# Last graph attention with exponential factors kept in the node rows and operands in PSUM, experts in groups of 4, 4, 4, 4, 4, 3, 2 tiles

## The diff under test

The preparation bounds the scores and writes, instead of the score alone, two exponentials per head into each row, beside the score, and a one after each head's 32 values, so that a row has 288 numbers (264 before). In the attention an edge's weight is the larger of two products of a row's factor and a node's factor; the running maximum, the exponentials and the rescaling per pass are gone, and VectorE's small operands lie in PSUM. All eight weighted rows of a pass are added by TensorE into one bank per tile, where VectorE had added them in pairs before. The loops stand inside a loop over bands of scores; with these inputs the count that the bound gives is small. The expert groups are cut anew and their steps placed anew. In every preparation with a normalisation the first group's products come before the second group's transposes. The core of the diff:

```diff
+                def raises(i):
+
+                    if i == 0:
+                        act.wait_ge(edges_in, 1)
+                    act.wait_ge(taken, (i + 1) * U)
+                    act.activation(turn_rows(i, VW, VW + H), turn_rows(i, PW, PW + H), ACT.Exp, bias=edge[:, 0:1])
+                    act.activation(turn_rows(i, VW + H, PW), turn_rows(i, PW, PW + H), ACT.Exp, bias=edge[:, 1:2], scale=SLOPE).then_inc(raised, 1)
...
+                    if i == 0 and norm:
+                        products(0)
+                        transposes(1)
+                        continue
...
-    G, ADDED = 4, SLOTS // 2
-    SIZES = (1,) + (G,) * ((c.NT - 1) // G)
+    G = 4
+    SIZES = (G,) * 5 + (3, 2)
...
-        p = ps[:, 7, 0:(SLOTS + 1) * H].rearrange("p (s h) -> p s h", h=H)
+        q = ps[:, 7, 0:2 * SLOTS * H].rearrange("p (s w) -> p s w", w=2 * H)
+        p = ps[:, 7, 2 * SLOTS * H:3 * SLOTS * H].rearrange("p (s h) -> p s h", h=H)
+        flat = ps[:, 7, 3 * SLOTS * H:3 * SLOTS * H + D]
+        mine = ps[:, 7, 3 * SLOTS * H + D:3 * SLOTS * H + D + 2 * H]
...
-            attend(0, [], [])
+            last = len(SIZES) - 1
+            for t in range(G):
+                attend(t, [], [])
             for j in range(G):
-                attend(1 + j, pair(2 * j, 0, 1, 0), pair(2 * j + 1, 0, 1, 0))
-            for j in range(G):
-                attend(1 + G + j, pair(2 * j, 1, G, 1), pair(2 * j + 1, 1, G, 1))
-            last = len(SIZES) - 1
-            with eng.Fori(3, last + 1) as i:
+                attend(G + j, pair(2 * j, 0, G, 0), pair(2 * j + 1, 0, G, 0))
+            with eng.Fori(1, G) as i:
                 for j in range(G):
-                    attend((i - 1) * G + (j + 1), pair(2 * j, i - 1, G, G), pair(2 * j + 1, i - 1, G, G))
-            for k in range(4):
-                steps([(8 + k, last - 1, G), (k, last, G)])
-            steps([(k, last, G) for k in range(4, 12)])
-
-        first_of = lambda g, size: 0 if size == 1 else (g - 1) * G + 1
+                    attend((i + 1) * G + j, pair(2 * j, i, G, G), pair(2 * j + 1, i, G, G))
+            fifth = lambda *places: [x for place in places for x in pair(place, 4, G, G)]
+            sixth = lambda *places: [x for place in places for x in pair(place, 5, 3, G)]
+            attend(20, fifth(0), fifth(1, 2))
+            attend(21, fifth(3, 4), fifth(5))
+            attend(22, fifth(6), fifth(7))
+            attend(23, sixth(0, 1), sixth(2, 3))
+            attend(24, sixth(4, 5, 6, 7) + [(8, 5, 3)], [])
+            steps([(0, last, 2), (9, 5, 3), (1, last, 2), (10, 5, 3), (2, last, 2), (11, 5, 3), (3, last, 2)])
+            steps([(k, last, 2) for k in range(4, 12)])
...
-                def weights(o):
-
-                    act.wait_ge(shifted, 1)
-                    act.sem_clear(shifted)
-                    act.activation(older_of(o), d[:, SLOTS, :], ACT.Exp).then_inc(aged, 1)
-                    act.wait_ge(released, 1)
-                    act.sem_clear(released)
-                    act.activation(p, d[:, :, :], ACT.Exp).then_inc(exped, 1)
-
-                def older_totals(t, o):
-
-                    act.wait_ge(aged, 1)
-                    act.sem_clear(aged)
-                    when(act, c, summed, o + t + 2)
-                    for k in range(H):
-                        ins = act.activation(weighed_rows(o)[:, SLOTS, k, :], totals(o - 1)[:, k * (DH + 1):(k + 1) * (DH + 1)],
-                                             ACT.Copy, scale=older_of(o)[:, k:k + 1])
-                    ins.then_inc(scaled, 1)
...
+                    act.activation(factors[:, :, :], factors[:, :, :], ACT.Exp).then_inc(raised, 1)
...
+                def sums(t, o, opening, closing):
                     when(pe, c, valued, o + t + 1)
-                    rows_now = weighed_rows(o)
-                    for k in range(ADDED):
-                        ins = pe.matmul(totals(o), c.ident[:, :], rows_now[:, k, :, :].rearrange("p h d -> p (h d)"),
-                                        start=(k == 0), stop=opening and k == ADDED - 1)
-                    if not opening:
-
-                        when(pe, c, scaled, o)
-                        ins = pe.matmul(totals(o), c.ident[:, :], rows_now[:, SLOTS, :, :].rearrange("p h d -> p (h d)"),
-                                        start=False, stop=True)
+                    rows_now = weighed_rows(o + t)
+                    for k in range(SLOTS):
+                        ins = pe.matmul(totals(t), c.ident[:, :], rows_now[:, k, :, :].rearrange("p h d -> p (h d)"),
+                                        start=opening and k == 0, stop=closing and k == SLOTS - 1, skip_group_check=True)
                     ins.then_inc(summed, 1)
...
+                def weights_of(t, o, row):
 
                     when(dve, c, arrived, o + 1)
-                    er = c.er[:, bass.ds(t * 8, H)].unsqueeze(1).broadcast_to([P, SLOTS, H])
-                    ch(dve.tensor_tensor(e[:, 0:SLOTS, :], buffer(o)[:, :, D:RW], er, ALU.add))
+                    ch(dve.tensor_tensor(q[:, :, :], buffer(o)[:, :, VW:PW], mine.unsqueeze(1).broadcast_to([P, SLOTS, 2 * H]), ALU.mult))
+                    ch(dve.tensor_reduce(p[:, :, :], q.rearrange("p s (a h) -> p s h a", a=2), AX, ALU.max))
                     if row is not None:
-                        ch(dve.tensor_tensor(e[:, 0:SLOTS, :], e[:, 0:SLOTS, :], mask_of(masks, row, H), ALU.add))
-                    ch(dve.scalar_tensor_tensor(e[:, 0:SLOTS, :], e[:, 0:SLOTS, :], SLOPE, e[:, 0:SLOTS, :], ALU.mult, ALU.max))
-                    ch(dve.tensor_reduce(top[:, :], e[:, :, :].rearrange("p s h -> p h s"), AX, ALU.max))
-                    if not opening:
-                        dve.wait_ge(exped, 1)
-                        dve.sem_clear(exped)
-                    ch(dve.tensor_tensor(d[:, :, :], e[:, :, :], top[:, :].unsqueeze(1).broadcast_to([P, SLOTS + 1, H]), ALU.subtract))
-                    dve.sem_inc(shifted, 1)
-                    ch.add(dve.tensor_copy(e[:, SLOTS, :], top[:, :]))
-
-                def values_of(t, o, closing, shared=False):
-
-                    rows_now = weighed_rows(o)
-                    if closing is not None:
-                        dve.wait_ge(exped, closing)
-                        dve.sem_clear(exped)
-                    weight = p[:, 0:SLOTS, :]
+                        ch(dve.tensor_tensor(p[:, :, :], p[:, :, :], mask_of(masks, row, H), ALU.mult))
+
+                def values_of(t, o, shared=False):
+
+                    rows_now = weighed_rows(o + t)
                     when(dve, c, summed, o + t + 1)
-                    ch.add(dve.tensor_copy(rows_now[:, 0:SLOTS, :, DH], weight))
-                    ch.add(dve.tensor_tensor(rows_now[:, 0:SLOTS, :, 0:DH], buffer(o)[:, :, 0:D].rearrange("p s (h d) -> p s h d", h=H),
-                                             weight.unsqueeze(3).broadcast_to([P, SLOTS, H, DH]), ALU.mult))
-                    ch.join()
-                    dve.sem_inc(released, 1)
+                    ch(dve.tensor_tensor(rows_now, buffer(o)[:, :, 0:VW].rearrange("p s (h d) -> p s h d", h=H),
+                                         p[:, :, :].unsqueeze(3).broadcast_to([P, SLOTS, H, DH + 1]), ALU.mult))
                     if not shared:
                         dve.sem_inc(freed, 1)
-                    ch(dve.tensor_tensor(rows_now[:, 0:SLOTS - ADDED, :, :], rows_now[:, 0:SLOTS - ADDED, :, :], rows_now[:, ADDED:SLOTS, :, :], ALU.add))
                     dve.sem_inc(valued, 1)
...
                 def tile(t, begins, ends, at):
+                    first, last = begins // SLOTS, ends // SLOTS
                     ch.restart()
-                    ch(dve.memset(e[:, SLOTS, :], START))
-                    first, last = begins // SLOTS, ends // SLOTS
-                    scores_of(t, first, begins % SLOTS, True)
-                    scores_of(t, first + 1, None, False)
-                    values_of(t, first, None)
+                    ch(dve.tensor_copy(mine, factors[:, bass.ds(t, 1), :].rearrange("p o h -> p (o h)")))
+                    weights_of(t, first, begins % SLOTS)
+                    values_of(t, first)
+                    at(0)
+                    with dve.Fori(first + 1, last) as o:
+                        ch.restart()
+                        weights_of(t, o, None)
+                        values_of(t, o)
                     ch.restart()
-                    at(0)
-                    with dve.Fori(first + 2, last) as o:
-                        ch.restart()
-                        scores_of(t, o, None, False)
-                        values_of(t, o - 1, None)
+                    weights_of(t, last, SLOTS + ends % SLOTS)
+                    values_of(t, last, shared=True)
+                    at(1)
                     ch.restart()
-                    scores_of(t, last, SLOTS + ends % SLOTS, False)
-                    values_of(t, last - 1, None)
```

(154 more changed lines are left out.)

183 lines of the change are left out of this document (128 added, 55 removed).

## The computation

```python
h = jnp.einsum('nf,fhd->nhd', x, W)
a_src = jnp.sum(h * att_src, axis=-1)
a_dst = jnp.sum(h * att_dst, axis=-1)
e = jax.nn.leaky_relu(a_src[src] + a_dst[dst], NEG_SLOPE)
e_max = jax.ops.segment_max(e, dst, num_segments=N)
e_exp = jnp.exp(e - e_max[dst])
denom = jax.ops.segment_sum(e_exp, dst, num_segments=N)
alpha = e_exp / (denom[dst] + 1e-16)
out = jax.ops.segment_sum(h[src] * alpha[:, :, None], dst, num_segments=N)
return jax.nn.relu(out.reshape(N, -1) + bias)
...
for e in range(E):
    h = jax.nn.gelu(tokens @ w1[e] + b1[e], approximate=False)
    out = out + combine[:, e:e + 1] * (h @ w2[e] + b2[e])
```

## Baseline

| | before |
|---|---|
| time, median of 3 runs | 5001.35 us (5001.05 to 5002.32) |
| span of the profiled execution | 5004.7 us |
| PE busy | 3154.4 us (63%) |
| VectorE (DVE) busy | 3072.0 us (61%) |
| ScalarE (ACT) busy | 1801.8 us (36%) |
| POOL busy | 1953.4 us (39%) |
| DMA, mean over the span | 100 GB/s |

### One profiled run, no edit

One profiled execution on the slowest core, in us unless ns is written; L12 is line 12 of the kernel. 1 busy time (PEld: TensorE's weight loads), 2 busy tenths in 40 slices (PEclk: granted clock), 3 DMA queues, 4 the chain that ended last, 5 costly groups with the idle time before them and its releaser, 6 DMA issues. The chain is left out here.

```text
span 5004.7 us, 72580 instructions
## 1 busy us (share of the span) xinstructions
PE 3154.4 (63%) x16499; PEld 2329.9 (47%) x16500; DVE 3072.0 (61%) x7378; ACT 1801.8 (36%) x3688; POOL 1953.4 (39%) x1879
## 2 busy tenths in 40 slices
PE   0531065698798695377844799768244566666667
PEld 0431055586686584355632344456223344444445
DVE  8887687687688656244537754542456666666663
ACT  0143043476575121144421544322123443433332
POOL 1136400200200251677732000036377776766651
PEclk9999999899898697588977899889667788888889
DMA  1412244552552323211225454422443333333340
GB/s 33 78 20 45 19 169 197 182 158 83 192 157 82 115 65 107 93 37 37 42 58 201 148 174 159 155 82 66 142 99 98 98 95 84 92 85 86 80 73 22
DMA packets 316390, 501.29 MB, mean 100 GB/s; under 512 B 142854, under 2 KB 230989, under 8 KB 314152
## 3 DMA queue, kind: packets, MB, share of 16 engines
q1 hardware_dynamic: 188710, 259.82, 16.5%
q0 software_dynamic: 83376, 189.53, 14.8%
q10 hardware_dynamic: 44114, 50.05, 2.9%
HBM read 366.97 MB, written 137.50 MB: 101 GB/s over the span
## 5 line engine op out<-in xcount | busy, mean ns | idle before, releaser
L2399 POOL DMA_INDIRECT l3a_got<-rows,l3a_idx x832 | 909.3, 1093 | 372.1 <-issue 251.6
L2488 PE MATMUL ps<-l3a_v,ident 128*128 x1016 | 381.4, 539 | 514.6 <-DVEq L2631 513.0
L1660 PE MATMUL ps<-l0a_all_rows,l0a_w 128*128 128x257 f32 x2500 | 558.4, 384 | 40.8 <-DVE l0a_w L1769 39.7
L2488 PEld LDWEIGHTS ps<-l3a_v,ident 128*128 128x128 f32 x1016 | 257.6, 265 | 620.6 <-issue 565.4
L1660 PEld LDWEIGHTS ps<-l0a_all_rows,l0a_w 128*128 128x128 f32 x2500 | 472.9, 191 | 127.0 <-issue 57.4
L2070 PE MATMUL ps<-l2a_table,l2a_count 128*128 128x512 bf16 x1875 | 409.3, 381 | 38.2 <-ACT l2a_count L1995 38.2
L2861 POOL DMA_INDIRECT l1a_got<-rows,l1a_idx x336 | 335.6, 999 | 117.4 <-issue 117.4
L2434 ACT ACTIVATE l3a_v<-ps,l3a_older x816 | 186.1, 290 | 408.3 <-PE ps L2493 347.2
L2070 PEld LDWEIGHTS ps<-l2a_table,l2a_count 128*128 128x128 bf16 x1875 | 184.0, 98 | 263.8 <-issue 46.1
L2624 DVE TENSOR_TENSOR l3a_v<-l3a_got,ps 128x2048 f32 x127 | 290.5, 2287 | 1.1 <-issue 1.1
L2884 PE MATMUL ps<-xt,l1w_w 128*128 x640 | 194.6, 460 | 119.4 <-ACT l1a_h L2939 74.4
(11 more groups left out here) (1017 smaller groups left out, 6643.3 us busy)
## 6 DMA issues: line engine op xcount, KB each, us to landing
l0a_held<-counts SPq DMA_DIRECT2D x130, 640.0 KB
counts<-count_held SPq DMA_DIRECT2D x13, 3200.0 KB
l2a_held<-counts SPq DMA_DIRECT2D x65, 640.0 KB, 3.8
l3a_got<-rows,l3a_idx POOLq DMA_INDIRECT x832
l_y<-l1a_y_sb ACTq DMA_DIRECT2D x20, 640.0 KB, 3.2
l2a_table<-rows SPq DMA_DIRECT2D x16, 640.0 KB, 5.2
l2a_state<-l1a_fresh ACTq DMA_DIRECT2D x1, 9984.0 KB
l2a_seen<-l2a_state POOLq DMA_DIRECT2D x12, 768.0 KB, 6.0
```

Source lines behind the costliest of these rows:

```text
L1660: ins = pe.matmul(sums_of(n, k, D + 1), w[:, at, k * P:(k + 1) * P], all_rows[:, at, 1:RW], start=(at == 0), stop=(at == HI - 1))
L2399: pool.indirect_dma_start(out=got[:, at:at + RW], out_offset=None, in_=rows[:, :], in_offset=bass.IndirectOffsetOnAxis(ap=idx[:, a, k:k + ...
L2488: ins = pe.matmul(totals(o), c.ident[:, :], rows_now[:, k, :, :].rearrange("p h d -> p (h d)"), start=(k == 0), stop=opening and k == ADDE ...
```

## On the chip

Run time went down by 3.1%.

| | before | after |
|---|---|---|
| time, median | 5001.84 us (5001.05 to 5005.33, 4 runs) | 4849.06 us (4848.72 to 4850.10, 4 runs) |
| span of the profiled execution | 5004.7 us | 4847.2 us |
| PE busy | 3154.4 us | 3243.8 us |
| VectorE busy | 3072.0 us | 2857.5 us |
| ScalarE busy | 1801.8 us | 1434.4 us |

The ratio is 0.969, with a 95% interval of 0.9679 to 0.9701. The change makes the kernel faster by 152.8 us, or 3.1%.

The account below looks back on a forecast made before the run. The prediction took the transfers that POOL issues to bound the last stage. Its terms summed as 5001 - 120 (waits) - 40 (gathers) - 45 (tail) + 20 (TensorE's stalls) = 4816, rounded to 4815 us, range 4745 to 4890.

Parts of the forecast that it names:

- three of its terms: Last stage: 120 us off buffer waits less 20 for TensorE's stalls, 40 off the gathers, 45 off the tail.
- The transfers that POOL issues bound the kernel: Last stage: POOL's 832 gathers (909.3 us) and their issuing (251.6 us) set the time, more than any engine's arithmetic.
- VectorE would no longer hold POOL up: Last stage: VectorE needs about 3.5 us per pass, so POOL's 120 us of waits for a free buffer go.
- TensorE's stalls: Last stage: 20 us charged for stalls of TensorE, which adds eight rows per pass where it took five.
- The gathers' mean would fall by 50 ns: Last stage: each gather 50 ns shorter from a mean of 1093 ns through VectorE's lighter SBUF traffic, 40 us.
- The tail: Behind the last gather: last group halved to two tiles, no expert step before the last row, 45 of 105 us off.
- TensorE would have 280 us more to do and fit beneath POOL's pace: Last stage: 6 more records per pass over 127 passes, roughly 280 us more busy time, just fitting at clock 1.00.
- The preparation ahead of the gathers was charged 0: Preparation: added exponentials, a bound and wider rows, but its first group passed on earlier; charged 0 us.
- The rival, TensorE as the bound at a clock of 0.83: Last stage: TensorE binds, expert bursts stall VectorE until gather buffers run out; about 5050 us; slower by over 0.2%: 0.05.

## Afterwards

### Why the prediction was right, and where its terms were off

The prediction was 4815 us in a range of 4745 to 4890, and the kernel took 4849.06, 152.8 us less than before instead of 186. What bounds the stage was foreseen. That the sum came so close is in part luck: three of its terms were too large by 26.5 and 27 us and too small by 37, and partly cancelled.

The main cause: POOL's chain of 832 gathers, which fetch the edges' rows for the attention, bounds the last stage, and 145.7 of the 157.5 us between the two profiled spans lie between the first gather and the end of the last. 77.0 us of this are the gathers themselves, from a mean of 1093 to 1000 ns, and 73.5 us are less waiting for a free buffer; the issuing between them took 4.8 us more. The first half comes from VectorE's addition of the weighted rows in pairs, which read two operands from SBUF: in the kernel before, 125 gathers began while one ran, and they were 74.6 us longer in all. It is shown by two runs as well. With the addition in pairs put back alone into the changed kernel, the mean is 1082 ns and the time 4929.4 us; with the weights of a pass moved from PSUM to SBUF, so that the product on VectorE has two SBUF inputs, the mean is 1227 ns and the time 5017.8 us. The second half comes from the rest of the change, and without it the first is worth nothing: with the addition alone taken out of the kernel before, the mean fell to 1006 ns and yet the time was 5014.6 us, beside 5006.8 for the kernel before, since the waits rose by 81 us. There each pass still went from TensorE's sum to ScalarE's rescaling and exponentials and back to VectorE, and the four more matmuls took up in that round what the addition had left. With the addition put back into the changed kernel, 62.7 us of waits were left of 120.4. So the rest of the change took most of them away; that it was the factors in the rows, which end the round, is read from the traces, as no run took them out alone. By the ratios to the kernel before, all of the change but the addition's removal is worth 78 us (0.984), the removal on top of it 77 (0.969), and the removal alone nothing (1.001).

Point by point:

- "The transfers that POOL issues bound the kernel": right for the last stage. After the change 1079 of the 1126 us from first to last gather are gathers and their issuing.
- VectorE would no longer hold POOL up, and 120 us of waits for a buffer would go, less 20 for TensorE's stalls: 73.5 went, and the term was too large by 26.5 us. VectorE alone is quick enough, with 4.4 to 4.6 us from pass to pass where the rows are there (3.5 were estimated), against the 10.4 us of eight gathers of 1.00 us with 0.30 us of issuing each. But 46.9 us of waits are left, 38.8 of them in the last tiles, where the new schedule sets more expert steps into a tile and VectorE waits in order for TensorE. The same kernel with the old schedule had 22.7 us of waits.
- The gathers' mean would fall by 50 ns, for VectorE's lighter SBUF traffic: it fell by 93 ns, and the term was too small by 37 us. The direction was right, the reason was not: what counts is not the amount of traffic, but whether an instruction of VectorE has two SBUF inputs. With nothing but the weights of a pass moved to SBUF, 64 numbers per partition, the gathers took 189 us more, and a product of the same length with its weights in PSUM delayed none.
- The tail, the part behind the last gather, would lose 45 us, as its group of tiles is halved and "no expert step stands before the last row": it lost 18. This is the step that failed. What stands after the last row (the result of the last tile's attention) did fall by 39 us, from 93.5 to 54.2 us between that row and the last expert's addition. But five expert steps of the group of three tiles now stand in the middle of the last tile, ahead of its row, as the diff's `attend(24, ...)` has it, so that the row ends 41.3 us after the last gather instead of 23.7. In the timeline of the changed kernel VectorE waits for TensorE and adds up the experts' results (L2875), and begins the next pass (L2750) only at 4754.48 us, 21 us after the last gather ended. The last tile's row ends with L2796:

```profile
4734.93 1.27 DVE L2875 SCALAR_TENSOR_TENSOR x<-ps,l3a_g_now,x 128x256 f32<-128x256 f32 x3 [11.02 <-PE ps L2651]
...
4752.51 1.27 DVE L2875 SCALAR_TENSOR_TENSOR x<-ps,l3a_g_now,x 128x256 f32<-128x256 f32 x3 [3.96 <-PE ps L2651]
...
4754.48 0.30 DVE L2750 TENSOR_TENSOR ps<-l3a_got,ps 128x128 f32<-128x128 f32 x1 [0.70 <-DVE x L2875]
...
4774.07 0.42 DVE L2796 TENSOR_TENSOR x<-ps,x 128x256 f32<-128x256 f32 x1
...
4827.84 0.88 DVE L2875 SCALAR_TENSOR_TENSOR x<-ps,l3a_g_now,x 128x256 f32<-128x256 f32 x2 [2.47 <-PE ps L2651]
```

The same two points in the kernel before, where the last gather ended at 4872.64 us:

```profile
4895.89 0.43 DVE L2660 SCALAR_TENSOR_TENSOR x<-l3a_flat,x 128x256 f32 x1 [0.16 <-DVE l3a_flat L2658]
...
4988.15 1.66 DVE L2738 SCALAR_TENSOR_TENSOR x<-ps,l3a_g_now,x 128x256 f32<-128x256 f32 x4 [4.20 <-PE ps L2540]
```

- With the old expert groups and their schedule put back into the changed kernel, the tail is 14.8 us longer and the gathers' part 23.1 us shorter; beside each other on one chip that kernel took 4840.6 us against 4854.0. So the new groups are not part of the gain.
- TensorE would have 280 us more to do and fit beneath POOL's pace: it fits, but it took only 90 us more on its sums (547.2 us against 456.8 with the older totals). The granted clock rose from 0.83 to between 0.93 and 0.96 from 4000 to 4600 us, while TensorE went from about 130 busy us in 200 to 165 and more, and a record became shorter. Halving its sums again, with the addition put back, did not pay for the addition.
- The preparation ahead of the gathers was charged 0: the first gather starts 6.2 us later. No run shows which part of it costs this.
- The end of the stage took 3.6 us more, 18.5 against 14.9 us from the last expert's addition to the end. The loop that prepares a next band of scores ran its body once at the end though no band follows: the trace has the passes of one band, and yet new factors are worked out behind the last addition and written to the rows until 4835.3 us. That is the last work on the chain that ends the kernel.

The rival, TensorE as the bound at a clock of 0.83, did not come about: the busier engine had the higher clock.

### What to carry to other kernels

Where POOL's indirect transfers set the pace, look for VectorE instructions with two SBUF inputs that run beside them: an addition of 1.26 us per pass cost 0.5 to 0.6 us of POOL's time each, and the cure is an operand in PSUM or the addition on TensorE. Here it paid to take work off one engine only when the pass no longer went round through the engine that took the work over: taking the addition off VectorE was worth nothing with the round by ScalarE and some 77 us without it. Expert steps that are moved ahead of the last row are not gone; see what they hold up there before counting a shorter tail as gain.

### What the runs showed of the hardware that was not expected

- The delay of a gather follows the overlap closely. One that started 0.49, 0.85 or 1.91 us before the end of a VectorE instruction with two SBUF inputs took 0.36, 0.71 or 1.77 us longer than its 1.00 us. It goes one way only: where the gather had begun first, neither it nor the addition took longer (1.00 and 1.26 us, 72 times in the kernel before).
- An operand in PSUM did not make VectorE faster: the product of 2112 elements took 2354 ns with the weights in PSUM and 2359 ns in SBUF. The gain of that place is POOL's alone.
- The gathers' time on POOL did not grow with the row: 264 numbers a row or 288, a gather that met nothing took 1.00 us.
